# A first attention stage rebuilt: V stationary in P times V, GpSimd scaling P ahead of the transposes, and pairs of heads pipelined over slots

**Profiler page.** How to read it: one execution, slowest core, us unless ns; L and a number is a source line. 1 busy time by engine, 2 the same in 40 slices (tenths; PEclk the granted TensorE clock), 3 DMA queues, 4 the chain that set the end, 5 groups by cost and what they waited for, 6 DMA issues and landing times.

```text
span 5458.5 us, 123013 instructions
## 1 busy us (share of the span) xinstructions
PE 5064.8 (93%) x34252; PEld 4001.0 (73%) x34252; DVE 3804.4 (70%) x14441; ACT 3445.5 (63%) x10979; POOL 3488.0 (64%) x5090
## 2 busy tenths in 40 slices
PE   9999999799999999999999999999999999999997
PEld 6777777677777777777777777777777777777775
DVE  2234444478787778787778777877777777787876
ACT  2223333377777777777677776777777777777775
POOL 0000000378778778788777787877887777887775
PEclk6557777699999999999999999999999999999998
DMA  1000000000000000000000000000000000000000
GB/s 61 0 0 0 0 0 0 12 1 2 1 1 1 22 2 1 1 1 8 15 1 1 1 8 15 2 1 1 1 22 2 1 1 1 8 3 1 1 1 17
DMA packets 8866, 29.97 MB, mean 5 GB/s; under 512 B 704, under 2 KB 5568, under 8 KB 7232
## 3 DMA queue, kind: packets, MB, share of 16 engines
q1 hardware_dynamic: 8256, 23.79, 1.2%
HBM read 21.69 MB, written 2.10 MB: 4 GB/s over the span
## 4 chain that ended last, share of the span: by engine, by line
PE 36%; DVE 26%; issue 14%; ACT 13%; POOL 9%; DVEq 2%; ACTq 0%; DMA 0%; POOLq 0%; SPq 0%
ACT pp L1067 8%; DVE pp L874 8%; DVE qkx L862 6%; DVE qkc L861 6%; POOL pp L1170 4%; PE NV L679 3%; POOL qks L1164 3%; PE SS L460 3%; PE SS L459 3%; PE QK L561 2%; PE NV L681 2%; POOL qkr L1180 2%; DVE fval L925 2%; DVE nb L874 2%; PE TT L509 2%
## 5 line engine op out<-in xcount | busy, mean ns | idle before, releaser
L1164 POOL TENSOR_TENSOR qks<-qkx,sinw 128x512 f32<-128x512 f32 x768 | 980.4, 1277 | 890.9 <-DVE qkx L862 870.4
L1067 ACT ACTIVATE pp<-pp,nb 128x128 f32<-128x128 f32 (+1 forms) x3072 | 1235.9, 404 | 317.4 <-DVE nb L874 315.6
L1170 POOL TENSOR_SCALAR pp<-pp,rec 128x128 f32<-128x128 f32 (+1 forms) x3072 | 1127.2, 387 | 4.0 <-DVE rec L830 4.0
L874 DVE CUSTOM_DVE_ANT_0 pp<-SS,cst,rq 128x128 f32<-128x128 f32 (+1 forms) x3072 | 944.6, 363 | 135.8 <-issue 66.1
L1180 POOL TENSOR_TENSOR qkr<-qkc,qks 128x512 f32<-128x512 f32 x768 | 985.5, 1283 | 0.2
L1053 ACT ACTIVATE pt<-TT 128x512 f32<-128x512 f32 x768 | 458.5, 597 | 756.0 <-PE TT L587 755.9
L1132 POOL TENSOR_TENSOR wr<-wa,wh 128x256 fp32r<-128x256 f32 x48 | 35.1, 731 | 1002.5 <-ACT wh L1016 1001.0
L679 PE MATMUL NV<-sq,cst 128*128 128x256 f32 x1536 | 527.4, 426 | 147.7 <-DVE rq L887 141.7
L861 DVE TENSOR_TENSOR qkc<-QK,cosw 128x512 f32<-128x512 f32 x768 | 527.4, 687 | 144.7 <-PE QK L563 135.6
L1067 ACT ACTIVATION_READ_ACCUMULATOR pp<-pp,nb 128x1 f32 x3072 | 574.9, 187 | 0.0
L862 DVE STREAM_SHUFFLE qkx<-QK 128x512 f32<-128x512 f32 x768 | 563.1, 733 | 0.0
(11 more groups left out here) (156 smaller groups left out, 12260.3 us busy)
## 6 DMA issues: line engine op xcount, KB each, us to landing
wa<-in_attn_w SPq DMA_DIRECT2D x6, 1538.0 KB, 6.7
wf<-in_ffn_w SPq DMA_DIRECT2D x6, 512.0 KB, 3.8
wf<-in_ffn_w SPq DMA_DIRECT2D x6, 388.0 KB, 4.3
stream<-in_x SPq DMA_DIRECT2D x4, 512.0 KB, 12.4
out_y<-skip SPq DMA_DIRECT2D x4, 512.0 KB, 3.7
toep<-in_toeplitz SPq DMA_DIRECT2D x1, 1536.0 KB, 10.8
cst<-in_consts SPq DMA_DIRECT2D x1, 1168.5 KB, 7.5
wf<-in_ffn_w SPq DMA_DIRECT2D x6, 192.5 KB, 2.4
```

The source lines that it names most:

```text
L874: last = v.tensor_tensor_reduce(pp[:, par, i, lo:hi], SS[:, i, lo:hi], cst[:, C_LOCAL + lo:C_LOCAL + hi], rq[:, par, k:k + 1], BIG, ALU.ad ...
L1067: last = a(pp[:, par, i, lo:hi], pp[:, par, i, lo:hi], ACT.Exp, bias=nb[:, par, k:k + 1], scale=-1.0, accum_out=psum[:, par, k:k + 1])
L1164: g.tensor_tensor(qks[:, p % 2, :], qkx[:, p % 2, :], sinw[:, :], ALU.mult).then_inc(qks_ready, 1)
L1170: last = g.tensor_scalar(pp[:, par, i, lo:hi], pp[:, par, i, lo:hi], rec[:, par, k:k + 1], 1.0, ALU.mult, ALU.mult)
```

**Timings so far.**

| what | value |
|---|---|
| time, median of 3 runs (lowest to highest) | 5452.88 us (5442.53 to 5452.95) |
| the profiled execution: its own time, and its span in the trace | 5460.3 us, 5458.5 us |
| busy share of the span: TensorE / VectorE / ScalarE / GpSimd | 93% / 70% / 63% / 64% |
| the first stage's last VectorE instruction ends | about 1018 us after the span's start |
| ScalarE, an Exp of 128 columns in the first stage | 368 ns |
| ScalarE, reading the accumulator after an Exp (second stage) | 187 ns |

**Reference program.**

```python
# first stage (reference, cut); x is (16, 256, 128), H = 16, hd = 8
qkv = layernorm(x) @ w_qkv.T + b_qkv                # then split into q, k, v by head
att = einsum('bhqd,bhkd->bhqk', q, k) / sqrt(hd) + bias      # bias depends on i - j, and on the head
att = softmax(where(tril, att, -inf), axis=-1)
out = einsum('bhqk,bhkd->bhqd', att, v)
x = x + out @ w_proj.T + b_proj
# second stage: on layernorm(x), six layers of
x = attn_layer(shift_tokens(x), ...) + x            # 16 heads of 64, window of 32
x = ffn_layer(shift_tokens(x), ...) + x
```

**Modification.** The stage goes through pairs of heads (j and j+8), one pair per slot, with 8 slots a sequence. The heads are put in another order, so that the two of a pair lie on different strips of 32 partitions; one of them has the Toeplitz bias and the other the rest. Scores of a pair take two PSUM banks, and two such pairs of banks take turns. The exponentials give the row sums by their accumulator; VectorE takes the reciprocals, GpSimd multiplies P by them, and then come the transposes. In P times V the stationary operand is now a 32-column piece of V (8 columns of one head, zeros elsewhere) and the transposed P streams through; the result comes out with the features on the partitions, so the transposes and the normalising of the output are gone. The layer norm subtracts the mean by a matmul with a centring matrix and is placed elsewhere among the slots.

```diff
-        ao0 = sb0("ao0", [P, TQ, D])
+        psum0 = sb0("psum0", [P, 2, 2 * TQ])
+        pp0 = sb0("pp0", [P, 2, 2, S0W])
 ...
# TensorE, one slot
+                    scores0(b, j, prev)
+                    if prev or j >= 2:
+                        transposes0(G, j % 2, prev or j >= 3)
+                    if prev or j >= 3:
+                        values0(b, j)
...
+            def scores0(b, j, prev):
+                G = b * NP0 + j
+                sx = (SS, QY)[j % 2]
...
+                if prev or j >= 2:
+                    pe.wait_ge(p0_ready, G - 1 + FIRST)
...
+                mm(sx[:, 0, 0:S0W], identr[:, :], tr[:, ts], start=True, stop=False)
+                mm(sx[:, 0, 0:S0W], identr[:, :], th[:, ts], start=False, stop=False)
+                mm(sx[:, 1, 0:S0W], identb[:, :], causalb[:, :], start=True, stop=False)
+                for t, (lo, hi) in enumerate(((0, P), (P, S0W))):
+                    for i in range(2):
+                        f = STRIP * (2 * i + j % 2)
+                        last = mm(sx[:, i, lo:hi], qh[f:f + STRIP, c, t * P:(t + 1) * P], kh[f:f + STRIP, c, 0:hi - lo],
+                                  start=False, stop=(t == TQ - 1))
+                last.then_inc(s0_done, 1)
+
+            def transposes0(G, par, old):
+
+                pe.wait_ge(sc0_ready, G - 1 + FIRST)
...
+                for i in range(2):
+                    for k in range(3):
+                        last = nc.tensor.transpose(TN[:, i, k * P:(k + 1) * P], pp0[:, par, i, k * P:(k + 1) * P], ident)
                 last.then_inc(t0_done, 1)
 
-                mm(o[:, 0, hh, :], pt0[:, h % 2, 0:P], v0[:, 0, hh, :], start=True, stop=True)
-                mm(o[:, 1, hh, :], pt0[:, h % 2, P:2 * P], v0[:, 0, hh, :], start=True, stop=False)
-                mm(o[:, 1, hh, :], pt0[:, h % 2, 2 * P:3 * P], v0[:, 1, hh, :], start=False, stop=True)\
-                    .then_inc(pv0_done, 1)
...
                 for t in range(TQ):
+                    for i in range(2):
+                        ct = 2 * i + jj // HPC0
+                        o = OO[ct * STRIP:(ct + 1) * STRIP, t * P:T]
+                        w = v0[:, t, ct, hh * STRIP:(hh + 1) * STRIP]
+                        m = pt0[:, par, i, 0:T] if t == 0 else pt0[:, par, i, T:S0W]
+                        last = mm(o, w, m, start=(hh == 0 and t == 0), stop=(hh == HPC0 - 1 and t == TQ - 1),
+                                  skip_group_check=True)
+                last.then_inc(pv0_done, 1)
# VectorE, one slot
+                    if far and j == 0:
+                        scale(slot(stream, b - 2), 2 * b - 1)
+                    if j == 2:
+                        k_evac(b, 1)
+                    if nxt and j == 4:
+                        scale(xn[:, :], 2 * b if prev else 1)
+                    if prev or j >= 1:
+                        reciprocal(G, (j - 1) % 2, prev or j >= 3)
+                    dve.wait_ge(s0_done, G + 1 + FIRST)
+                    if prev or j >= 2:
+                        dve.wait_ge(p0_ready, G - 1 + FIRST)
+                    v.tensor_reduce(nmax0[:, j % 2, 0:2], sx[:, :, 0:P], AX, ALU.max, negate=True)
+                    v.tensor_reduce(nmax0[:, j % 2, 2:4], sx[:, :, P:S0W], AX, ALU.max, negate=True)\
                         .then_inc(max0_ready, 1)
+                    if prev or j >= 2:
+                        pt_evac(G, j % 2, prev or j >= 4)
...
+            def reciprocal(G, par, old):
+                dve.wait_ge(p0_ready, G + FIRST)
...
+                v.reciprocal(rec0[:, par, :], psum0[:, par, :]).then_inc(rec0_ready, 1)
# ScalarE, one slot (q_evac, squares and deviation stand ahead of this)
+                    act.wait_ge(max0_ready, G + 1 + FIRST)
+                    if prev or j >= 2:
+                        act.wait_ge(t0_done, G - 1 + FIRST)
+                        act.wait_ge(rec0_ready, G - 1 + FIRST)
+                    for i in range(2):
+                        for t, (lo, hi) in enumerate(((0, P), (P, S0W))):
+                            k = 2 * t + i
+                            last = a(pp0[:, j % 2, i, lo:hi], sx[:, i, lo:hi], ACT.Exp, bias=nmax0[:, j % 2, k:k + 1],
+                                     accum_out=psum0[:, j % 2, k:k + 1])
+                    last.then_inc(p0_ready, 1)
# GpSimd, one slot
+            def scale0(G, par):
+
+                pool.wait_ge(rec0_ready, G + FIRST)
+                g.tensor_tensor(pp0[:, par, 0, 0:P], pp0[:, par, 0, 0:P], rec0[:, par, 0:1].to_broadcast([P, P]), ALU.mult)
+                for k in range(1, 2 * TQ):
+                    i, t = k % 2, k // 2
+                    lo, hi = (0, P) if t == 0 else (P, S0W)
+                    last = g.tensor_scalar(pp0[:, par, i, lo:hi], pp0[:, par, i, lo:hi], rec0[:, par, k:k + 1], 1.0,
+                                           ALU.mult, ALU.mult)
+                last.then_inc(sc0_ready, 1)
```

More of the change, by code:

```diff
@@ L30 @@
 NC0 = H // HPC0
+NP0 = H // 2
+VW0 = STRIP + HD0
 HD = 64
@@ L159, in bank, with pair @@
             return ctx.enter_context(nc.psum_tensor(name, [P, 512], F32))
-        QK, YY, NV, TT, OO, FF = [bank(n) for n in ("QK", "YY", "NV", "TT", "OO", "FF")]
-        SS = ctx.enter_context(nc.psum_tensor("SS", [P, 2, 512], F32))
+        def pair(name):
+            return ctx.enter_context(nc.psum_tensor(name, [P, 2, 512], F32))
+        OO, FF = bank("OO"), bank("FF")
+        SS, QY, TN = pair("SS"), pair("QY"), pair("TN")
         S0, S1 = SS[:, 0, :], SS[:, 1, :]
+        QK, YY = QY[:, 0, :], QY[:, 1, :]
+        TT, NV = TN[:, 0, :], TN[:, 1, :]
         ident = cst[:, C_ID:C_ID + P]
@@ L250, in sequence_kernel @@
         bias0_ready = sem("bias0_ready")
+        sc0_ready = sem("sc0_ready")
         low_ready = sem("low_ready")
@@ L279, in slot @@
             return t[:, bass.ds(n * T, T)]
-        SLOT_V, SLOT_Q1, SLOT_OUT, SLOT_K1, SLOT_Y, SLOT_MEAN2, SLOT_VAR2 = 0, 1, 3, 3, 4, 5, 6
-        SLOT_MEAN1, SLOT_VAR1, SLOT_Q0, SLOT_K0 = 8, 9, 11, 12
         def attention0(eng, prepare, body, finish):
             prepare()
[L291 to L294, removed]
+            body(0, False, False, True)
+            body(1, True, False, True)
+            with eng.Fori(2, B - 1) as b:
+                body(b, True, True, True)
+            body(B - 1, True, True, False)
             finish()
@@ L426, in prepare @@
                 pe.wait_ge(x0_in, 16)
-                mean(slot(stream, 0), 0)
+                pe.wait_ge(consts_in, 16)
+                centre(slot(stream, 0))
                 variance(0)
                 pe.wait_ge(hope_in, 32)
-                pe.wait_ge(consts_in, 16)
-                for c in range(2):
+                for c in range(NC0):
                     last = mm(OO[:, c:c + 1], cst[0:64, C_POS + c * P:C_POS + (c + 1) * P],
@@ new lines, in prepare, with body @@
+                project(A_Q, 0, q0_done)
+                pe.wait_ge(q0_ready, 1 + FIRST)
+                project(A_K, 0, k0_done)
+            def body(b, prev, far, nxt):
+                for j in range(NP0):
+                    G = b * NP0 + j
+                    if far and j == 0:
+                        variance(2 * b - 1)
+                    if j == 1:
+                        if far:
+                            pe.wait_ge(ln_ready, 2 * b + FIRST)
+                        pe.wait_ge(k0_ready, 2 * b + 1 + FIRST)
+                        project(A_Q, 1, q0_done)
+                    if j == 2:
+                        pe.wait_ge(q0_ready, 2 * b + 2 + FIRST)
+                        project(A_K, 1, k0_done)
+                    if nxt and j == 4:
+                        variance(2 * b if prev else 1)
+                    if nxt and j == 5:
+                        pe.wait_ge(ln_ready, (2 * b + 1 if prev else 2) + FIRST)
+                        project(A_Q, 0, q0_done)
+                    scores0(b, j, prev)
+                    if nxt and j == 3:
+                        if not prev:
+                            pe.wait_ge(x_in, 48)
+                        pe.wait_ge(v0_ready, b + 1 + FIRST)
+                        centre(slot(stream, b + 1))
+                    if prev and j == 7:
+                        pe.wait_ge(x1_ready, b + FIRST)
+                        centre(slot(skip, b - 1))
+                    if prev or j >= 2:
+                        transposes0(G, j % 2, prev or j >= 3)
+                    if prev or j >= 3:
+                        values0(b, j)
+                    if j == 2:
+                        pe.wait_ge(k0_ready, 2 * b + 2 + FIRST)
@@ L472, in body @@
                         for t in range(TQ):
-                            last = mm(NV[:, t * P:(t + 1) * P], xn[:, t * P:(t + 1) * P], hw[:, A_V:A_V + P],
+                            last = mm(FF[:, t * P:(t + 1) * P], xn[:, t * P:(t + 1) * P], hw[:, A_V:A_V + P],
                                       start=True, stop=True)
                         last.then_inc(v0_done, 1)
[L476 to L509, removed]
```

(169 more changed lines are left out.)

136 lines of the change are left out of this document (38 added, 98 removed).

**Forecast.** TensorE's slots and the loop of maxima, exponentials and reciprocal, 31 us per sequence each, with norms and friction 38; 16 sequences 608 us, with 30 of setup near 640 instead of 1018, saving about 380: 5075 us, 8 in 10 between 4990 and 5250.

**Outcome.** Change in run time: -9.0%.

The kernel after takes 4964.26 us (median of 4 runs, 4959.47 to 4967.33) against 5452.91 us before: a ratio of 0.910, with a 95% interval of 0.906 to 0.913. The profiled execution took 4966.66 us; its span is 4964.8 us.

A forecast was written before the change was run, and what follows sets the result against it.

The forecast's parts named there:

- the second limit: First stage: VectorE's maxima and reciprocal and ScalarE's exponentials wait on each other, 3.9 us a slot, 31 us per sequence.
- the friction laid on top: First stage: some friction between two limits of the same size, not priced separately, giving 38 us per sequence.
- the norms on top of the loop: First stage: the two norms of a sequence stand in the loop and add 2 to 3 us to its 31.
- The price of TensorE's slot: First stage: bias, Q times K, transposes, P times V, projections and norms of two heads, about 3.9 us, 31 per sequence.
- TensorE's prices from rows near full clock: Second-stage rows applied to the first stage: four 128-column passes 0.32 us, four of 160 0.38, four transposes 0.41.
- its strongest rival: First stage: TensorE stays at 0.50, 63 us of matmuls a sequence plus waits, kernel 5480 us; slower was given 0.06.
- GpSimd's scaling: First stage: GpSimd's multiplications, some 2 us a slot, fit beside the loop.

**Why the kernel is faster, and why the forecast was too cautious.**

- **What was forecast.** A TensorE slot of about 3.9 us for two heads at nearly full clock, a second limit of 3.9 us from the loop of maxima, exponentials and reciprocals with the two norms on top, and 38 us a sequence because two limits of the same size would rub; 5075 us, and a range that began at 4990. Measured were 4964.26 us and 31.3 us a sequence.

- **The step that failed** is the second limit, and the friction laid on top. The loop was priced by adding up mean lengths. Instructions in a row on one engine overlap in the records: four exponentials and four accumulator reads were priced at 2.4 us and take 1.72, and the maxima with the hand-overs take 1.06 instead of 1.29. The loop closes in 2.86 us, a good microsecond below TensorE's slot, and this slack also swallows the two norms of a sequence. With one bias matmul of 0.17 us taken out of each slot, a sequence took 29.9 instead of 31.3 us, which is TensorE's saving and nothing else. So the loop is no second limit. Of the 6.7 us a sequence too much, 2 to 3 were the norms on top of the loop, and the larger part was friction, which the forecast put in without a price and which came to nothing. They make 16 x 6.7 = 107 us; 5075 - 107 = 4968 us.

- **The price of TensorE's slot came out right:** 31 us a sequence by rows of the second stage, 31.3 measured. Its parts were less even, and in the sum they made up for each other. Bias, 0.6 by the forecast, took 0.81 us and the transposes 0.80 instead of 0.6; Q times K took 0.86 and P times V 0.78, about as priced (0.9 and 0.85); that leaves about 0.7 a slot for projections and norms, priced at 0.9. That the errors cancelled was luck.

- **The main cause, in numbers.** A sequence fell from 62.1 to 31.3 us, 30.8 us. The kernel before at full clock would take 42.3 us, by an estimate from a run of it with V stationary alone, which had the full clock and 46.6 us, less the 0.27 us a head by which that form was dearer; the sequences of the kernel before that had the full clock half of the time give 42 us as well. So about 20 of the 30.8 us are the clock, and 11 are less TensorE time at the same clock: two thirds and one third. Over 16 sequences the two make 493 us; the stage ended 486 us earlier.

- **What lifted the clock.** Not fuller use in the sense of fewer gaps: TensorE had none, before or after. Four mixes of matmuls in the same slots of pairs tell it apart: two strips with V stationary had the clock at 1.00 and took 31.3 us a sequence; two strips with P stationary 1.00 and 34.2 us; one strip with V stationary 1.00 and 41.6 us; one strip with P stationary 0.50 and 73.2 us. Only the last, which is the mix of the kernel before, stays slow. Each of the two changes is enough for the clock. The two runs on one strip are single ones, and the run on two strips with P stationary comes from another chip; the kernel before was slower on that chip (5563 us), which speaks against the chip as the cause. Why this mix keeps the clock low, no run shows, nor why the kernel before got from 0.50 to full speed half of the time late in its stage while the run on one strip with P stationary did not. The forecast took TensorE's prices from rows near full clock and gave no reason why the clock should rise, so that two thirds of the gain came as assumed was luck; its strongest rival, 0.50 all through at 63 us a sequence, did not come about. The Trainium skill ("TensorE: Matmul & The Clock Gate", Part 1: The HAM clock gate) says that the half clock is the default and that "activity releases the throttle"; read as busy time, the rows disagree, with 200 us of 200 busy at 0.50.

- **What the 11 us at equal clock are.** Two heads on different strips run side by side: their matmuls start 6 to 7 ns apart in the records. On one strip Q times K of the pair takes 1.50 instead of 0.86 us and P times V 1.41 instead of 0.78, 10.3 us a sequence. The Trainium skill ("TensorE: Matmul & The Clock Gate", Part 3: Packing small matmuls) says that matmuls on distinct strips run concurrently, with starts about 4 ns apart; the trace agrees in kind, with 6 to 7 ns. V stationary without its strips gives nothing at equal clock: for single heads it cost 0.27 us a head more than P stationary. With the strips it is worth at least 3.0 us a sequence: with P stationary again and the strips kept, a sequence took 34.2 us, without the transposes of the output that this form would need.

- **GpSimd's scaling** hid behind the rest as forecast: it worked 84.4 of 200 us, about 1.65 us a slot, while TensorE bound the slots. No run took it out alone, and V stationary needs the rows scaled ahead, since the result has the features on the partitions.

**What to carry to other kernels.**

When TensorE is busy without a gap, read the granted clock before pricing its work: here two thirds of the gain came from a mix of matmuls at 1.00 instead of 0.50 to 0.74, and two quite different changes each brought it. Price a loop across engines by the distance from its start to its next start in a timeline, not by adding mean lengths, which overlap when instructions follow each other on an engine (here 1.72 us against 2.4). And small heads are worth placing on different strips of 32: here Q times K of two took 0.86 us, against 0.84 for one.

**What the runs showed of the hardware.**

- TensorE's clock fell from 1.00 to 0.50 while TensorE had no gap, and stayed at 0.50 from 118 us to the end of the stage at 1192 us, with Q times K on one strip of 32 rows together with matmuls of 9 columns; replacing either kind gave 1.00 throughout the stage.
- In the kernel before the clock stood at 0.50 from 30 us to about 420 us in one trace and to about 344 us in another, and then alternated between full and half speed, with TensorE busy throughout. A sequence took 78.2 us before that moment and 54.6 after it, so the moment alone moved the kernel by some 23 us.
- For one head P times V with 32 columns of V stationary took 0.77 us, against 0.59 us with P stationary and 9 columns streamed, at the same clock.
- With the two heads of a pair one behind the other in the program, the records still show their matmuls starting two by two, 13 ns apart. Whether the build or the chip brings them together wasn't settled.
